# Per-partition scaling of 128x128 tiles on ScalarE with bias and scale, in a fused attention and expert kernel

**Profile.** One profiled execution on the slowest core, in us unless ns is written; L12 is line 12 of the kernel. 1 busy time (PEld: TensorE's weight loads), 2 busy tenths in 40 slices (PEclk: granted clock), 3 DMA queues, 4 the chain that ended last, 5 costly groups with the idle time before them and its releaser, 6 DMA issues.

```text
span 1581.1 us, 21021 instructions
## 1 busy us (share of the span) xinstructions
PE 1345.1 (85%) x7184; PEld 910.8 (58%) x7184; DVE 1192.2 (75%) x2637; ACT 798.9 (51%) x1390; POOL 456.4 (29%) x358
## 2 busy tenths in 40 slices
PE   3358898988988989889889888877699999999997
PEld 2235574564465466456456456444477677776775
DVE  4967878878977987887887886423767877877775
ACT  3214573573574564465465455337355455555553
POOL 4000050050041032023014005005444554554554
PEclk9569999999999999999999999888699999999999
DMA  4000000000000000000000002000000000000000
GB/s 148 3 11 15 1 14 8 8 14 8 8 14 8 8 14 1 15 14 1 15 9 7 15 6 114 15 1 7 5 1 7 8 1 7 8 1 7 8 7 7
DMA packets 14954, 22.50 MB, mean 14 GB/s; under 512 B 7040, under 2 KB 7808, under 8 KB 14208
## 3 DMA queue, kind: packets, MB, share of 16 engines
q1 hardware_dynamic: 14848, 21.16, 4.5%
HBM read 10.39 MB, written 2.10 MB: 8 GB/s over the span
## 4 chain that ended last, share of the span: by engine, by line
PE 42%; DVE 35%; issue 6%; ACT 6%; POOL 4%; DMA 4%; SPq 2%; DVEq 0%; POOLq 0%; ACTq 0%
DVE nm L795 6%; PE S L1105 5%; DVE sc_sb L778 4%; PE S L1107 4%; PE S L1106 4%; PE S L1198 4%; DVE m L776 4%; PE S L1199 3%; DVE sc_sb L764 3%; POOL h_lo L390 3%; PE V L1105 3%; DVE gu_sb L1045 3%; PE S L1228 3%; PE S L1229 2%; PE V L1106 2%
## 5 line engine op out<-in xcount | busy, mean ns | idle before, releaser
L417 POOL TENSOR_TENSOR h_lo<-hs_sb,h_hi 128x512 fp32r<-128x512 f32 x168 | 220.2, 1311 | 218.3 <-ACT h_hi L628 217.1
L495 ACT ACTIVATE scratch<-S 128x1024 f32<-128x1024 f32 (+3 forms) x256 | 174.6, 702 | 196.0 <-PE S L1229 193.1
L795 DVE TENSOR_REDUCE nm<-S 128x2 f32<-128x256 f32 (+3 forms) x256 | 200.9, 819 | 51.6 <-PE S L1199 50.1
L390 POOL TENSOR_TENSOR h_lo<-scratch,h_hi 128x512 fp32r<-128x512 f32 x128 | 165.5, 1306 | 127.7 <-ACT scratch L538 126.4
L1198 PE MATMUL S<-bad,nbig 128*128 128x384 bf16 (+3 forms) x512 | 155.6, 317 | 50.2 <-DVE nm L795 27.7
L1045 DVE TENSOR_TENSOR gu_sb<-sg_sb,S 128x512 f32<-128x512 f32 x168 | 114.8, 683 | 93.5 <-PE S L1107 55.9
L1199 PE MATMUL S<-k_g,q_m 128*128 128x384 f32 (+3 forms) x512 | 182.1, 441 | 0.0
L1229 PE MATMUL S<-q_m,k_g 128*128 128x256 f32 (+3 forms) x512 | 180.2, 430 | 0.0
L382 POOL TENSOR_TENSOR ve<-ms,rms_eps 128x4 f32<-128x4 f32 x8 | 1.6, 201 | 558.5 <-ACT aoT L523 558.5
L1228 PE MATMUL S<-badT,nbig 128*128 128x256 bf16 (+3 forms) x512 | 150.2, 309 | 13.0 <-DVE nm L795 7.5
L628 ACT CAST h_hi<-hs_sb 128x512 fp32r<-128x512 f32 x168 | 103.5, 616 | 99.5 <-DVE hs_sb L1053 95.6
(11 more groups left out here) (244 smaller groups left out, 3160.1 us busy)
## 6 DMA issues: line engine op xcount, KB each, us to landing
q_m<-q_g SPq DMA_DIRECT2D x128, 64.0 KB, 2.0
x_all<-in_x SPq DMA_DIRECT2D x8, 256.0 KB, 2.7
scratch<-in_w SPq DMA_DIRECT2D x2, 1024.0 KB, 6.1
q_m<-nmT SPq DMA_DIRECT2D x128, 2.0 KB, 1.7
out<-yout SPq DMA_DIRECT2D x8, 256.0 KB, 2.0
stage<-in_gate SPq DMA_DIRECT2D x1, 1344.0 KB, 5.7
stage<-in_up SPq DMA_DIRECT2D x1, 1344.0 KB, 8.5
stage<-in_down SPq DMA_DIRECT2D x1, 1344.0 KB, 11.3
```

The source lines that it names most:

```text
L390: nc.gpsimd.tensor_tensor(h_lo[:, n % HR, :], h_sb[:, n % HR, :], h_hi[:, n % HR, :].bitcast(F32), ALU.subtract).then_inc(lo_ready.sem, 1)
L417: nc.gpsimd.tensor_tensor(h2_lo[:, r, :], hs_sb[:, r, :], h2_hi[:, r, :].bitcast(F32), ALU.subtract).then_inc(lo2_ready.sem, 1)
L495: nc.scalar.activation(probs[:, e % 4, :, 0:w], S[:, 2 * p:2 * p + 2, 0:w], ACT.Exp, scale=SCALE)\
L795: nc.vector.tensor_reduce(nm[:, g, i, 2 * p:2 * p + 2], S[:, 2 * p:2 * p + 2, 0:n_i], AX.X, ALU.max, negate=True).then_inc(max_done.sem, 1)
```

**Starting point.**

| what | value |
|---|---|
| time, median of 3 (range) | 1599.77 us (1599.47 to 1600.32) |
| the profiled execution, its own time | 1582.96 us |
| its span in the trace | 1581.1 us |
| mean granted TensorE clock | 0.941 |
| TensorE busy (PE) | 1345.1 us, 85% |
| VectorE busy (DVE) | 1192.2 us, 75% |
| ScalarE busy (ACT) | 798.9 us, 51% |
| GpSimd busy (POOL) | 456.4 us, 29% |
| chain that ended last | PE 42%, DVE 35%, issue 6%, ACT 6%, POOL 4%, DMA 4%, SPq 2% |

**Task.**

```python
x = x + _layernorm(attn_ref(_layernorm(x)))     # attention + 4 experts (gelu)
x = x + _layernorm(ffn_ref(_layernorm(x)))      # 8 gated experts (silu)

# inside attn_ref
xn = rmsnorm(x, norm1_w)
idx_scores = einsum('bth,bths->bts', wI, relu(einsum('bthd,bsd->bths', qI, kI)))
_, topi = top_k(where(causal, idx_scores, NEG), 64)
attn = softmax(where(mask, q @ k / sqrt(8), NEG))
x = x + (attn @ v) @ wo
xn2 = rmsnorm(x, norm2_w)
probs = softmax(xn2 @ gate_w)                   # top 2 of 4, renormalised
h = gelu(xn2 @ w1 + b1); eo = h @ w2 + b2
out = x + sum_e w_e * eo_e
```

**Modification.** The scalings `(x - mean) * rstd` and `x * rms` of 128x128 tiles go from VectorE's `tensor_scalar` to ScalarE's `activation` with `Identity` (or `Copy`), a scale per partition and a bias per partition; VectorE makes the bias `-mean * rstd` (`norm_shift`, `tail_out`). VectorE's `norm_shift(b + 2)` stands where its `norm_apply(b + 2)` stood; ScalarE's `norm_apply(b + 2)` stands in its expert loop behind block 6. The addition of the tail is split off (`tail_add`). The low parts of the expert weights are made by VectorE (`moe_weights_low`) and no longer by GpSimd, and the prologue is put in another order: the front of batch 1 now stands between the rounds of the last ranking of batch 0.

```diff
 # GpSimd
             power(rsx, vex, 2 * NT, var_ready, 2, rstd_ready)
-            for n, (_, cols, hi, lo) in enumerate(SPLIT1[1:], 1):
-                pool.wait_ge(weights_hi.sem, n + 2)
-                nc.gpsimd.tensor_tensor(lo, stage1[:, n % 2, 0:cols], hi.bitcast(F32), ALU.subtract)\
-                    .then_inc(moe_weights_lo.sem, 1)
             body(0, False, True, True)
...
 # ScalarE
+            def norm_apply(b):
+                act.wait_ge(shift_ready.sem, shift_ready.at(b, 1))
+                for i in range(NT):
+                    last = nc.scalar.activation(xn[:, i, :], x_all[:, b, i, :], ACT.Identity, bias=nbx[:, NT + i:NT + i + 1],
+                                                scale=rsx[:, NT + i:NT + i + 1])
+                last.then_inc(xn_ready.sem, 1)
+
+            def first_norm(b):
+                if b >= 1:
+                    act.wait_ge(x2_ready.sem, x2_ready.at(b - 1, 1))
...
+            def tail_scale(b):
+                act.wait_ge(tail_shift.sem, tail_shift.at(b, 1))
...
                 for g in range(G):
                     exponentials(b, g, ahead)
                     group_out(b, g)
+                    if tail and g == 0:
+                        tail_scale(b - 1)
...
                 if ahead:
                     parts(b + 1, HI + 1)
                     values_in(b + 1)
+                act.wait_ge(rms_ready.sem, rms_ready.at(b, 1))
+                for i in range(NT):
+                    last = nc.scalar.activation(xm[:, i, :], x2[:, i, :], ACT.Copy, scale=rs[:, i:i + 1])
+                last.then_inc(xm_ready.sem, 1)
+                if ahead:
+                    first_norm(b + 1)
                     for n in range(HI + 2, HI + G + 1):
                         parts(b + 1, n)
...
                     if ahead and n == MASK_AT + LAG1:
                         masks_in(b + 1)
+                    if front and n == 6:
+                        norm_apply(b + 2)
                     if front and n == N1 - 2:
...
+            norm_apply(0)
+            first_norm(0)
             for n in range(HI):
                 parts(0, n)
             index_keys(0)
             weights_high(2)
             for i in range(NT):
+                if i == 1:
+                    norm_apply(1)
                 relus(0, i)
...
 # VectorE
-            def norm_apply(b):
+            def norm_shift(b):
                 dve.wait_ge(rstd_ready.sem, rstd_ready.at(b, 1))
-                for i in range(NT):
-                    last = nc.vector.tensor_scalar(xn[:, i, :], x_all[:, b, i, :], mvx[:, i, 0:1], rsx[:, NT + i:NT + i + 1],
-                                                   ALU.subtract, ALU.mult)
-                last.then_inc(xn_ready.sem, 1)
...
+                st.add(nc.vector.scalar_tensor_tensor(nbx[:, 0:NT], mvx[:, :, 0], -1.0, rsx[:, 0:NT], ALU.mult, ALU.mult))
+                st.done()
+                nc.vector.scalar_tensor_tensor(nbx[:, NT:2 * NT], mvx[:, :, 0], -1.0, rsx[:, NT:2 * NT], ALU.mult, ALU.mult)\
+                  .then_inc(shift_ready.sem, 1)
...
             def tail_out(b):
                 dve.wait_ge(rstd1_ready.sem, rstd1_ready.at(b, 1))
-                for i in range(NT):
-                    st.add(nc.vector.tensor_scalar(x2[:, i, :], x2[:, i, :], mv[:, i, 0:1], rs[:, i:i + 1],
-                                                   ALU.subtract, ALU.mult))
-                st.done()
+                nc.vector.scalar_tensor_tensor(nbt[:, :], mv[:, :, 0], -1.0, rs[:, :], ALU.mult, ALU.mult).then_inc(tail_shift.sem, 1)
+
+            def tail_add(b):
+                dve.wait_ge(tail_scaled.sem, tail_scaled.at(b, 1))
                 nc.vector.tensor_tensor(x_all[:, b, :, :], x_all[:, b, :, :], x2[:, :, :], ALU.add).then_inc(xmid_done.sem, 1)
...
                     if g + 2 < G:
                         row_max(b, g + 2)
+                    if tail and g == 0:
+                        tail_add(b - 1)
...
                 if front:
-                    norm_apply(b + 2)
+                    norm_shift(b + 2)
                 expert_out(b, 0)
...
             norm(0)
-            first_norm(0)
-            front(0)
-            norm(1)
-            for i in range(NT):
+            norm_split(0)
+            moe_weights_low(1)
+            index_weights(0)
+            for n in range(HI):
+                assemble(0, n)
+            index_keys(0)
+            norm_stats(1)
+            for i in range(NT - 1):
                 rank_keys(0, i)
                 pick(0, i)
+                if i == 0:
+                    moe_weights_low(2)
+                    norm_shift(1)
                 for n in (HI + 2 * i, HI + 2 * i + 1):
                     assemble(0, n)
-            front(1)
+            rank_keys(0, NT - 1)
+            for n in (NSPLIT - 2, NSPLIT - 1):
+                assemble(0, n)
+            norm_split(1)
+            rounds(sc_sb[:, :], 2)
+            index_weights(1)
+            assemble(1, 0)
+            assemble(1, 1)
+            rounds(sc_sb[:, :], 2)
+            assemble(1, 2)
+            assemble(1, 3)
+            index_keys(1)
+            pick(0, NT - 1, 4)
             st.restart()
...
 # TensorE
-                if b >= 1:
+                if b == 1:
+                    pe.wait_ge(split_done.sem, split_done.at(0, NSPLIT))
+                elif b >= 2:
                     pe.wait_ge(badT_ready.sem, badT_ready.at(b - 1, NT))
                 transposed(M1, lambda i: xn[:, i, :], ident[:, :]).then_inc(xnT_ps.sem, 1)
...
-                        if g == 0 and (i, p) == (1, 1) and b >= 1:
-                            expert_transpose(b - 1)
+                        if g == 0 and (i, p) == (1, 1):
+                            if b >= 1:
+                                expert_transpose(b - 1)
+                            else:
+                                mask_transpose(0)
...
-            mask_transpose(0)
             x_front(1)
             pe.wait_ge(moe_weights_lo.sem, 2)
             body(0, False, True, True)
```

More of the change, by code:

```diff
@@ L142, in build @@
             sig("up_ps", N1), sig("h_ready", N1), sig("lo_ready", N1), sig("down_done", N1))
+        shift_ready, x1_ready, tail_shift, tail_scaled = (
+            sig("shift_ready"), sig("x1_ready"), sig("tail_shift"), sig("tail_scaled"))
         eo_done, ff_ps, ff_added, var1_ready, rstd1_ready, xmid_done = (
@@ L222, in build @@
         negm = sb("negm", [P, NT])
+        nbx = sb("nbx", [P, 2 * NT])
+        nbt = sb("nbt", [P, NT])
         ge = sb("ge", [P, NT, E1])
@@ L501, in exponentials @@
                                 relus(b + 1, NT - 1, [HI - 1])
+            def norm_apply(b):
[8 more added lines that the diff above has]
+                for i in range(NT):
+                    last = nc.scalar.activation(x1[:, i, :], x_all[:, b, i, :], ACT.Identity, bias=nbx[:, i:i + 1],
+                                                scale=rsx[:, i:i + 1])
+                last.then_inc(x1_ready.sem, 1)
+            def tail_scale(b):
+                act.wait_ge(tail_shift.sem, tail_shift.at(b, 1))
+                for i in range(NT):
+                    last = nc.scalar.activation(x2[:, i, :], x2[:, i, :], ACT.Identity, bias=nbt[:, i:i + 1],
+                                                scale=rs[:, i:i + 1])
+                last.then_inc(tail_scaled.sem, 1)
             def group_out(b, g):
@@ L571, in _ @@
                 parts(0, n)
-            masks_in(0)
             for n in range(HI):
@@ L575, in _ @@
             index_keys(1)
+            masks_in(0)
             body(0, False, True, True)
@@ L580, in _ @@
             body(NB - 1, True, False, False)
+            tail_scale(NB - 1)
             act.wait_ge(ff_ps.sem, NB)
@@ L707, in norm_stats @@
             def norm_stats(b):
+                if b >= 1:
+                    dve.wait_ge(x1_ready.sem, x1_ready.at(b - 1, 1))
                 dve.wait_ge(x_loaded.sem, x_loaded.at(b, 16))
@@ L712, in norm_stats @@
                   .then_inc(var_ready.sem, 1)
-            def norm_apply(b):
+            def norm_shift(b):
                 dve.wait_ge(rstd_ready.sem, rstd_ready.at(b, 1))
-                for i in range(NT):
-                    last = nc.vector.tensor_scalar(xn[:, i, :], x_all[:, b, i, :], mvx[:, i, 0:1], rsx[:, NT + i:NT + i + 1],
-                                                   ALU.subtract, ALU.mult)
-                last.then_inc(xn_ready.sem, 1)
-            def first_norm(b):
-                for i in range(NT):
-                    st.add(nc.vector.tensor_scalar(x1[:, i, :], x_all[:, b, i, :], mvx[:, i, 0:1], rsx[:, i:i + 1],
-                                                   ALU.subtract, ALU.mult))
+                st.add(nc.vector.scalar_tensor_tensor(nbx[:, 0:NT], mvx[:, :, 0], -1.0, rsx[:, 0:NT], ALU.mult, ALU.mult))
+                st.done()
+                nc.vector.scalar_tensor_tensor(nbx[:, NT:2 * NT], mvx[:, :, 0], -1.0, rsx[:, NT:2 * NT], ALU.mult, ALU.mult)\
```

(32 more changed lines are left out.)

**Effect.** The edit cost 1.9% of the run time.

The changed kernel took 1624.4 us (median of 4, 1620.85 to 1631.31) against 1599.62 us for the kernel before (median of 4, 1590.88 to 1600.32): a ratio of 1.0187 on record, 95% interval 1.0154 to 1.0220. It is slower by 25 us between the medians (1.0155) and by some 30 us, 25 to 35, by the ratio on record; both lie beyond the forecast range of 1589 to 1617.

What follows compares the result with a forecast made beforehand. VectorE's ranking was taken to pace the prologue, and TensorE and ScalarE handing over to each other the expert blocks. Prologue, expert blocks and tail summed as 1599.8 - 11 + 15 + 2 = 1606 us, range 1589 to 1617.

Steps and rivals of the forecast that it cites:

- the stall on ScalarE: Expert blocks: ScalarE, in order, stands before block 7 from about 338.0 to 340.1, then scales for 0.9 us.
- I count +2.5 us for each of the six bodies with a front, +15.: Expert blocks: ScalarE's wait and scaling leave TensorE without its next spread weights; +2.5 us a body, +15 us.
- priced at 0.9 us: Expert blocks: ScalarE's scaling before block 7, after its wait for the shift, was to take 0.9 us.
- a larger loss: Expert blocks, outside the sum: TensorE's idle time may lower its granted clock behind the stall; no size given.
- about 0.3 us in each of seven bodies, +2: Tail: its addition lands before a ranking step, costing about 0.3 us in each of seven bodies, +2 us.
- The other scalings move at equal price.: Scalings other than those priced separately: moving them from VectorE to ScalarE adds nothing to the sum.
- -11 us: Prologue: earlier ranking gains about 5 us, batch 1's front filling ranking gaps some 6 us; together -11 us.
- about 5 forecast: Prologue: VectorE starts ranking about 9 us earlier but makes the second low weight itself; about 5 us gained.
- some 6 forecast: Prologue's end: batch 1's serial front of 12.6 us gets its gaps filled by about four ranking rounds; some 6 us.

**Why the prediction was wrong: the stall was seen, its size was not.**

The main cause of the measured loss is the scaling of the next norm in the expert blocks, put on ScalarE at a place where its input is not yet made. With that part alone put back on VectorE the kernel took 1594.88 us, 0.9986 of the kernel before (0.9958 to 1.0014), where the whole change took 1.0187: 2.0%, some 32 us, give or take 7.

- **The direction.** The forecast was slower, 1606 us, with the stall on ScalarE as the largest term. It came out slower, 1624.4 us. The mechanism was the one named: VectorE's shift (the bias, -mean * rstd) comes behind its last ranking step, ScalarE waits for it in order ahead of expert block 7, 1.97 us where about 2.1 were forecast, and TensorE then lacks the copy that ScalarE makes behind that block. By the ratios, with one part after another put back, the prologue, this scaling, the tail and the other scalings come to -12, +32, +5 and +5 us, where -11, +15, +2 and 0 were forecast; only the first two are clear of the intervals.
- **The step that failed: "I count +2.5 us for each of the six bodies with a front, +15."** The term, ScalarE's stall in the expert blocks, measured some 32 us by that run, and 13.51 - 8.46 = 5.05 us a body in the traces. It was mis-sized in two ways. ScalarE's scaling of four tiles was priced at 0.9 us, for which no row was given, and took 1.66 us, so that TensorE stood for 3.45 us. And behind that gap the granted clock fell, which the sum left at nothing: the stretch from the last ranking result to the next norm's split ran at 1.00 before and at 0.76 to 0.87 after, in one body with 512-column matmuls 0.43 us apart (1.2 GHz) and not 0.23 (2.4 GHz) for some 5 us. With idle TensorE filled by 14 spare matmuls the clock stayed at 1.00 in all six bodies and this stretch fell from 13.51 to 11.90 us in the mean. So in the traces about 3.4 us a body are waiting and 1.6 us clock. The prediction named the clock as "a larger loss" beside the sum; it belonged in it.
- **Wait or work.** With ScalarE's scaling put two blocks later, where its input is ready, the kernel took 1.0070 of the kernel before: the place is worth some 19 of the 32 us. The rest, 13 us give or take 6, is ScalarE's own work on an engine that TensorE waits for: in the traces about 1.0 us a body, behind the norm's split, or 6 us. The other half stays open: the profiled executions of the two kernels differ by 5 us, but that of the kernel with this scaling on VectorE is the longest of its ten, 5.5 us over their median.
- **The tail, "about 0.3 us in each of seven bodies, +2".** This saw the addition that lands before a ranking step and not that ScalarE's scaling, 1.65 us, stands ahead of the relus, so that TensorE waits 1.85 us and VectorE 3.75 us. In the traces it costs 1.4 us a body; with the tail back on VectorE the kernel took 1.0150, some 6 us less, with intervals that overlap. Here too a part is the clock. In the kernel with the next norm's scaling put two blocks later all six bodies have the wait of 1.85 us; the stretch from the first to the second ranking result took 22.4 us in the two bodies where the granted clock of its first 12 us stayed at 1.00, and 23.2 to 23.3 us in the four where it was 0.86.
- **"The other scalings move at equal price."** The scaling of the router's input took 0.88 us for four tiles on VectorE and 1.28 us on ScalarE, and the stretch from the residual sum to the router's maximum grew from 8.76 to 9.57 us. With only this scaling and that of the residual's norm left on ScalarE, beside the changed prologue, the kernel took 0.9955, against 0.9926 with the prologue's part alone: some 5 us, with intervals that overlap, so not shown.
- **The prologue, "-11 us".** Right in size and in both of its parts: the prologue's part alone took 0.9926 (0.9895 to 0.9957), some 12 us less. In the traces ranking was 5.7 us earlier behind the second low weight (about 5 forecast), and another 6.8 us were gained up to the first body's row maxima (some 6 forecast). Ranking began 9.5 us earlier, since VectorE's four scalings had taken 9.54 us beside GpSimd's 9.01 us of low weights. "SBUF — State Buffer" of the Trainium skill, section "Who interferes with whom", says that VectorE's `tensor_scalar` can take a port pair that it shares with GpSimd, and that the instruction issued first holds the pair for its whole length while the other stands. The trace agrees: the same instruction took 0.34 us apart from GpSimd, and 4.57 and 4.53 us beside GpSimd's two instructions of 4.56 and 4.50 us.
- **The price of one scaling on ScalarE.** One tile of 128x128 with bias and scale took 480 ns in the median and with scale alone 387 ns, and four in a row, which overlap, took 1.65 and 1.28 us. "ScalarE: Activation LUTs" of the Trainium skill, section "What ACT_TABLE_LOAD costs", gives an activation with immediate scale and bias 186 ns plus 0.833 ns a column, and 93 ns more for each operand that is one value per partition. That makes 479 ns with two such operands and 386 ns with one, as an estimate. The trace agrees.

The lines of the changed kernel that this last point rests on (columns: line, engine, operation, operands, count, then shortest, median and longest in ns):

```profile
L506 ACT ACTIVATE xn<-x_all,nbx,rsx x32: 477/480/497, 14.9 to 868.4; 128x128 f32<-128x128 f32 x32
```

```profile
L554 ACT ACTIVATE xm<-x,rs x32: 386/387/403, 180.0 to 1098.6; 128x128 f32<-128x128 f32 x32
```

**What to carry to other kernels.**

Before work goes from a busy engine to an idle one, look at when its input is ready and at what stands behind it in the new engine's order: here VectorE, with the scaling put back on it, still idled 3.9 us before it had work again, while ScalarE, half idle over the span, was at that point the engine that TensorE waited for. A gap of a few microseconds in front of TensorE is priced with the slow matmuls behind it. And a change of several parts is timed part by part: here one part gained about 12 us and another lost about 32.

**What the runs showed of the hardware.**

- TensorE's granted clock fell behind a gap of 3.45 us in all six bodies of the changed kernel, and in none where the gap was filled to 0.19 us; with the gap of 3.44 us and the tail back on VectorE it fell in five of six. In the attention it fell behind a gap of 1.85 us in 22 of 24 bodies (the four kernels with the tail on ScalarE, six bodies each), and where that gap was 0.33 us in 2 of 24 (the four with the tail on VectorE). Behind the gap of 3.45 us of body 1 the matmuls ran 0.43 us apart for about 5 us.
- Executions of the same kernel spread by 0.9%: that before the change took from 1586.86 us, at a mean granted clock of 0.941, to 1601.3 us, at 0.929, in one set of runs on one chip.
- A product of two small operands on VectorE is not always short: the shift of 128x4 values took 0.15 us, but 1.25 us beside a GpSimd instruction in the kernel with the next norm's scaling put two blocks later, where it ended with that instruction:

```profile
335.26 1.53 POOL L394 TENSOR_TENSOR h_lo<-scratch,h_hi 128x512 fp32r<-128x512 f32 x1 [0.38 <-ACT scratch L568]
335.56 1.25 DVE L755 SCALAR_TENSOR_TENSOR nbx<-mvx,rsx 128x4 f32<-128x4 f32 x1
```
